# Attention outputs of two quads of heads in one group of 32 rows

**Profile.** The page is one execution under the profiler, slowest core; times in us unless marked ns, Lnnn a source line. Parts: engine busy times, 40 slices in busy tenths (PEclk is TensorE's granted clock), DMA queues, the critical chain, the costliest instruction groups (busy, mean ns, idle before and its releaser), DMA issues.

```text
span 335.1 us, 8355 instructions
## 1 busy us (share of the span) xinstructions
PE 307.1 (92%) x3219; PEld 245.8 (73%) x3228; DVE 217.5 (65%) x492; ACT 153.5 (46%) x277; POOL 112.4 (34%) x214
## 2 busy tenths in 40 slices
PE   5794988998999989999989999999999999999995
PEld 1573776775878757777776776778877889888885
DVE  1541757878798956956878865767486645845522
ACT  2131134353643476477284568647535653525120
POOL 5493111126730680591591332415232300201000
PEclk9997899999999999999999999999999999999999
DMA  4523977413420150042051372504462001101221
GB/s 145 152 64 102 323 123 176 112 38 79 125 65 4 28 162 3 3 127 65 4 147 43 82 223 79 159 4 114 111 177 48 4 32 53 46 0 33 83 75 63
DMA packets 34751, 29.14 MB, mean 87 GB/s; under 512 B 4680, under 2 KB 33264, under 8 KB 34712
## 3 DMA queue, kind: packets, MB, share of 16 engines
q1 hardware_dynamic: 34344, 28.44, 31.1%
q10 hardware_dynamic: 368, 0.16, 0.2%
HBM read 9.48 MB, written 2.12 MB: 35 GB/s over the span
## 4 chain that ended last, share of the span: by engine, by line
PE 67%; POOL 11%; DVE 6%; DMA 6%; issue 5%; SPq 2%; ACT 1%; ACTq 0%; POOLq 0%; DVEq 0%
PE m_ps L1261 11%; PE m_ps L1381 7%; PE o_ps L1360 6%; PE o_ps L1207 6%; PE t_ps L1327 5%; PE m_ps L1268 5%; PE s_ps L1289 5%; DMA q_st<-max_t 4%; PE m_ps L1394 3%; PE s_ps L1298 2%; PE m_ps L1420 2%; POOL swapped L822 2%; POOL k_st L749 2%; PE m_ps L1373 2%; PE m_ps L1411 2%
## 5 line engine op out<-in xcount | busy, mean ns | idle before, releaser
L925 ACT ACTIVATE prob<-t_ps,lift 128x512 f32<-128x512 f32 x128 | 83.3, 684 | 50.8 <-DVE t_ps L1090 20.4
L1082 DVE TENSOR_REDUCE neg_max<-s_ps 128x2 f32<-128x512 f32 x96 | 62.3, 680 | 19.7 <-PE s_ps L1289 19.4
L1207 PE MATMUL o_ps<-idle_bf 128*128 128x104 bf16 x734 | 55.7, 211 | 0.0
L1207 PEld LDWEIGHTS o_ps<-idle_bf 128*128 128x128 bf16 x734 | 45.4, 99 | 7.4 <-issue 2.1
L1261 PE MATMUL m_ps<-xn,w_sb 128*128 128x256 f32 x192 | 45.9, 383 | 0.8 <-issue 0.8
L1289 PE MATMUL s_ps<-k_st,q_st 96*128 96x256 bf16 x192 | 35.6, 277 | 7.2 <-issue 7.0
L1261 PEld LDWEIGHTS m_ps<-xn,w_sb 128*128 128x128 f32 x192 | 34.8, 190 | 5.3 <-issue 0.9
L1327 PE MATMUL t_ps<-q_st,k_st 98*128 98x256 bf16 x192 | 34.3, 273 | 1.9 <-DMA q_st<-max_t 1.8
L1360 PE MATMUL o_ps<-prob,v_sb 128*32 128x256 f32 (+2 forms) x768 | 35.6, 312 | 0.2
L1381 PE MATMUL m_ps<-o_ch,w_out_sb 128*128 128x256 f32 x128 | 29.4, 383 | 0.0
L816 POOL TENSOR_TENSOR o_turned<-o_turned,inv_sum 128x128 f32<-128x128 f32 x40 | 16.0, 402 | 35.4 <-DVE inv_sum L1099 34.7
(11 more groups left out here) (114 smaller groups left out, 475.7 us busy)
## 6 DMA issues: line engine op xcount, KB each, us to landing
q_st<-high SPq DMA_DIRECT2D x24, 128.0 KB, 2.4
k_st<-high SPq DMA_DIRECT2D x24, 128.0 KB, 2.4
w_sb<-in_w SPq DMA_DIRECT2D x3, 768.0 KB, 5.3
bias_kq<-bias_dram SPq DMA_DIRECT2D x2, 1024.0 KB, 7.7
q_st<-mid SPq DMA_DIRECT2D x16, 128.0 KB, 2.4
k_st<-mid SPq DMA_DIRECT2D x16, 128.0 KB, 2.4
x_in<-in_x SPq DMA_DIRECT2D x4, 256.0 KB, 3.1
bias_qk<-bias_bf_dram SPq DMA_DIRECT2D x2, 512.0 KB, 4.6
```

Source lines behind the costliest of these rows:

```text
L925: nc.scalar.activation(prob[(n - 1) % NPROB][:], t_ps[(n - 1) % 2][:, :], ACT.Exp, scale=SCALE, bias=lift[:]).then_inc(exp_done, 1)
L1082: v.tensor_reduce(out=neg_max[turn_of(u) % 2][:, :, j], in_=s_ps[(n - 1) % 2][:, :].rearrange("p (q k) -> p q k", q=2), axis=AX.X, op=ALU. ...
L1207: mm(o_ps[(quad - 1) % 2][:, 512 - FILL_COLS:512], idle_bf[:], idle_bf[:, 0:FILL_COLS], start=False, stop=True, skip_group_check=True)
```

**Timings so far.**

| | before |
|---|---|
| time, median of 3 | 336.05 us (335.15 to 336.15) |
| time of the profiled execution | 336.85 us |
| its span in the trace | 335.1 us |
| TensorE matmul (PE) busy | 307.1 us, 92% |
| TensorE weight load (PEld) busy | 245.8 us, 73% |
| VectorE (DVE) busy | 217.5 us, 65% |
| ScalarE (ACT) busy | 153.5 us, 46% |
| GpSimd (POOL) busy | 112.4 us, 34% |
| chain that ended last | PE 67%, POOL 11%, DVE 6%, DMA 6%, issue 5% |

**Computes.**

```python
x = x + L0(gn(x))  # 8 heads of 16: over the 16 x 16 axes of the channel-wise image
x = x + L1(gn(x))  # 16 heads of 16, 256 tokens, rope
x = x + L2(gn(x))  # 16 heads of 16, each chunk of tokens sees itself and the chunk before
x = x + L3(gn(x))  # attention along rows and along columns
...
# L0
out = jnp.einsum('bhnm,bhmd->bhnd', attn, v)
out = out.transpose(0, 1, 3, 2)
out = jnp.einsum('bhft,ch->bcft', out, w_out)
# L1 (L2 likewise, without a bias)
o = jnp.einsum('bhqk,bhkd->bhqd', attn, v)
o = o.transpose(0, 2, 1, 3).reshape(b, h, w, HEADS * HEAD_DIM)
return o @ w_out + b_out
```

**Change tried.** A turn back takes the outputs of two quads. GpSimd's scaling writes the 16 rows of a head of the first quad into the first half of a group of 32 and those of the second quad into the second half, in a new pair of buffers `o_pair`. One transposition then turns both, and the output product takes two row tiles instead of four (layer 0: one instead of two). The output weights are loaded in that row order, by 8 transfers for each of layers 1 and 2 instead of 4, and need no zero rows; layer 0's expanded weights are built in one operation instead of two. The scaling waits until the `o_pair` that it writes has been turned, and the next transposition to tokens waits for the scaling instead of for the turn back.

The tables TIMES, LAGS and FILLS are replaced as a whole, so the order of all items of all engines differs too. The entries of FILLS sum to 734 before and to 752 after; those of unit 7 and later to 97 and 111. Of these tables the diff shows a few lines.

```diff
-        "delta_out": np.tile(np.eye(QROWS, D, dtype=f), (QUAD, 1)),
...
             quad = (j - LAG) // per_quad
-            out += [("values", u, quad), ("normalise", u, quad), ("turn_back", u, quad)]
+            out += [("values", u, quad), ("normalise", u, quad)]
+            if quad % 2:
+                out.append(("turn_back", u, quad // 2))
...
-    "turn_back": {0: [1304.91, 1342.3], 1: [2451.54, 2522.08], 2: [2895.6, 3106.72], 3: [3576.37, 3776.61],
-        4: [4263.84, 4421.81, 4563.9, 5074.87], 5: [5226.37, 5339.46, 5555.81, 6098.11],
...
+    "turn_back": {0: [1969.67], 1: [3435.67], 2: [4395.7], 3: [5330.98], 4: [6208.85, 7275.19], 5: [7657.87, 9093.73],
+        6: [10056.07, 10460.3], 7: [11669.82, 12305.27], 8: [13422.85, 13744.72], 9: [14591.35, 14820.02],
...
-    "out": {0: [1507.05], 1: [2582.1], 2: [3198.07], 3: [4227.04], 4: [5110.14], 5: [6341.75], 6: [7561.32],
-        7: [8676.18], 8: [9461.77], 9: [10094.09], 10: [11207.73], 11: [12045.91]},
...
+    "out": {0: [2071.63], 1: [3571.61], 2: [4521.5], 3: [5649.13], 4: [7321.45], 5: [9265.53], 6: [10917.75],
+        7: [12573.51], 8: [13908.56], 9: [14892.66], 10: [15804.77], 11: [17363.68]},
...
-    "tensor": {"values": 1.453},
...
+    "tensor": {"values": 49.608},
...
-    ("gn_mean", 2): 3, ("proj", 1, "xr"): 6, ("proj", 1, "qk"): 20, ("proj", 1, "v"): 7, ("scores", 0, 0): 18,
...
+    ("proj", 1, "xr"): 6, ("gn_mean", 2): 3, ("proj", 1, "qk"): 20, ("proj", 1, "v"): 1, ("scores", 0, 0): 11,
...
+    ("scores", 6, 15): 2, ("out", 5): 1, ("exp", 6, 6): 5, ("exp", 6, 7): 4, ("scores", 7, 0): 5, ("scores", 7, 2): 9,
+    ("exp", 6, 8): 1, ("scores", 7, 5): 2, ("scores", 7, 6): 4, ("exp", 6, 10): 2, ("scores", 7, 7): 2,
+    ("values", 6, 3): 1, ("out", 6): 1, ("exp", 7, 5): 1, ("gn_mean", 10): 3, ("exp", 8, 1): 1, ("maxrows", 8, 1): 6,
+    ("exp", 9, 3): 1, ("scores", 10, 1): 1, ("scores", 10, 4): 6, ("scores", 10, 5): 2, ("gn_mean", 12): 5,
+    ("scores", 10, 6): 4, ("exp", 10, 0): 1, ("values", 10, 0): 2, ("exp", 10, 3): 3, ("exp", 10, 4): 11,
+    ("exp", 10, 7): 1, ("values", 10, 2): 3, ("maxrows", 11, 1): 2, ("exp", 11, 2): 1, ("axial_scores", 12): 2,
+    ("proj", 14, "k"): 1, ("out", 11): 1, ("gn_mean", 15): 10, ("axial_rows", 13): 4, ("proj", 15, "k"): 2,
+    ("axial_cols", 15): 1,
...
-        w_out_rep = sb("w_out_rep", [P, 2, IMG])
+        w_out_rep = sb("w_out_rep", [P, IMG])
         w_in_big = sb("w_in_big", [P, TT, 8, D])
-        w_out_big = sb("w_out_big", [P, 2, IMG, D])
+        w_out_big = sb("w_out_big", [P, IMG, D])
         w_qk_sb = sb("w_qk_sb", [P, 2 * P])
         w1_sb = sb("w1_sb", [P, CT, 3 * C])
-        w1_out_sb = sb("w1_out_sb", [P, 16 // QUAD, C])
+        w1_out_sb = sb("w1_out_sb", [P, CT, C])
         w2_sb = sb("w2_sb", [P, CT, 3 * C])
-        w2_out_sb = sb("w2_out_sb", [P, 16 // QUAD, C])
+        w2_out_sb = sb("w2_out_sb", [P, CT, C])
...
         o_turned = [sb(f"o_turned{i}", [P, TOK // QROWS, QROWS]) for i in range(2)]
         inv_sum = [sb(f"inv_sum{i}", [P, TOK // QROWS, 1]) for i in range(2)]
-        o_ch = [sb(f"o_ch{i}", [P, 16 // QUAD, TOK]) for i in range(2)]
+        o_pair = [sb(f"o_pair{i}", [P, TOK // QROWS, 2, D]) for i in range(2)]
+        o_ch = [sb(f"o_ch{i}", [P, CT, TOK]) for i in range(2)]
...
+        n_back = count("turn_back")
...
-        N_FILLS = 3 + 2 * NSTACK + 5
+        N_FILLS = 3 + 2 * NSTACK + 3
...
-            for quad in range(2):
-                src = bass.AP(w_out0.tensor, quad * QUAD * IMG, [[IMG, QUAD], [0, QROWS], [1, IMG]])
-                sp.dma_start(w_out_rep[:, quad, :], src).then_inc(w_out_loaded, 16)
-            sp.dma_start(delta_out[:], delta_out_d).then_inc(w_out_loaded, 16)
+            for g in range(QUAD):
+                src = bass.AP(w_out0.tensor, g * IMG, [[QUAD * IMG, 2], [0, D], [1, IMG]])
+                sp.dma_start(w_out_rep[g * QROWS:(g + 1) * QROWS], src).then_inc(w_out_loaded, 16)
...
             def by_quad(dst, w):
 
-                return tuple((dst[g * QROWS:g * QROWS + D], bass.AP(w.tensor, g * D * C, [[C, D], [QUAD * D * C, 16 // QUAD], [1, C]]))
-                             for g in range(QUAD))
+                return tuple((dst[g * QROWS:(g + 1) * QROWS, m, :],
+                              bass.AP(w.tensor, (2 * m * QUAD + g) * D * C, [[QUAD * D * C, 2], [C, D], [1, C]]))
+                             for m in range(CT) for g in range(QUAD))
...
-            for_stack[NSTACK - 1] += [(w1_out_sb[:], 0.0), (w2_out_sb[:], 0.0), (block_rows[:], 0.0), (block_rows[:, 0, 0:CHUNK], OFF_BLOCK),
+            for_stack[NSTACK - 1] += [(block_rows[:], 0.0), (block_rows[:, 0, 0:CHUNK], OFF_BLOCK),
...
                     token, inv = o_turned[(n - 1) % 2], inv_sum[(n - 1) % 2]
                     pool.wait_ge(inv_done, n)
-                    pool.tensor_tensor(token[:, :, 0:D], token[:, :, 0:D], inv[:].broadcast_to([P, TOK // QROWS, D]),
-                                       ALU.mult).then_inc(o_scaled, 1)
+                    if n > 4:
+                        pool.wait_ge(o_ch_done, (n - 3) // 2)
+                    pool.tensor_tensor(o_pair[(n - 1) // 2 % 2][:, :, (n - 1) % 2, :], token[:, :, 0:D],
+                                       inv[:].broadcast_to([P, TOK // QROWS, D]), ALU.mult).then_inc(o_scaled, 1)
...
-                dve.wait_ge(w_out_loaded, 16 * 3)
-                for quad in range(2):
-                    v.tensor_tensor(w_out_big[:, quad], w_out_rep[:, quad, :].unsqueeze(2).broadcast_to([P, IMG, D]),
-                                    delta_out[:].unsqueeze(1).broadcast_to([P, IMG, D]), ALU.mult).then_inc(big_done, 1)
+                dve.wait_ge(w_out_loaded, 16 * 4)
+                v.tensor_tensor(w_out_big[:], w_out_rep[:].unsqueeze(2).broadcast_to([P, IMG, D]),
+                                delta[:].unsqueeze(1).broadcast_to([P, IMG, D]), ALU.mult).then_inc(big_done, 1)
...
-                    dve.wait_ge(l1_loaded, 16 * 8)
+                    dve.wait_ge(l1_loaded, 16 * 12)
...
                     quad, n = item[2], n_norm[item]
                     dve.wait_ge(values_done, n_values[("values", u, quad)])
                     if n > 2:
-                        dve.wait_ge(o_ch_done, n - 2)
+                        dve.wait_ge(o_scaled, n - 2)
                     token, inv = o_turned[(n - 1) % 2], inv_sum[(n - 1) % 2]
                     v.transpose(token[:].rearrange("p c r -> p (c r)"), o_ps[(n - 1) % 2][:, 0:TOK]).then_inc(o_free, 1)
                     dve.wait_ge(o_free, n)
                     v.reciprocal(inv[:], token[:, :, D:D + 1]).then_inc(inv_done, 1)
                 if kind == "turn_back":
-                    quad, n = item[2], n_norm[("normalise",) + item[1:]]
-                    dve.wait_ge(o_scaled, n)
-                    if quad == 0 and turn_of(u) >= 2:
+                    m, n = item[2], n_back[item]
+                    dve.wait_ge(o_scaled, 2 * n)
+                    if m == 0 and turn_of(u) >= 2:
                         dve.wait_ge(misc_ready, misc_filled(("out", stacked_before(u, 2))))
-                    v.transpose(o_ch[turn_of(u) % 2][:, quad, :], o_turned[(n - 1) % 2][:].rearrange("p c r -> p (c r)"))\
+                    v.transpose(o_ch[turn_of(u) % 2][:, m, :], o_pair[(n - 1) % 2][:].rearrange("p c s d -> p (c s d)"))\
                      .then_inc(o_ch_done, 1)
...
-                        pe.wait_ge((None, l1_loaded, l2_loaded, l3_loaded)[la], 16 * (0, 8, 5, 8)[la])
+                        pe.wait_ge((None, l1_loaded, l2_loaded, l3_loaded)[la], 16 * (0, 12, 9, 8)[la])
...
                 if kind == "out":
                     if u == 0:
-                        pe.wait_ge(big_done, 4)
-                    pe.wait_ge(o_ch_done, n_norm[("normalise", u, quads(u) - 1)])
+                        pe.wait_ge(big_done, 3)
+                    pe.wait_ge(o_ch_done, n_back[("turn_back", u, quads(u) // 2 - 1)])
                     o = o_ch[turn_of(u) % 2]
                     for ct in range(CT):
                         dst = bank[:, ct * TOK:(ct + 1) * TOK]
                         if la == 0:
-                            for quad in range(quads(u)):
-                                mm(dst, o[:, quad, ct * P:(ct + 1) * P],
-                                   w_out_big[:, quad].rearrange("p c f -> p (c f)"), start=quad == 0, stop=quad == 1)
+                            mm(dst, o[:, 0, ct * P:(ct + 1) * P], w_out_big[:].rearrange("p c f -> p (c f)"),
+                               start=True, stop=True)
                             for t in range(TT):
                                 ins = mm(dst[:, t * P:(t + 1) * P], x_in[b][:, t, ct * P:(ct + 1) * P], ident[:],
                                          start=False, stop=True, skip_group_check=True)
                         else:
                             w = (None, w1_out_sb, w2_out_sb)[la]
-                            for quad in range(quads(u)):
```

(138 more changed lines are left out.)

**Predicted.** Up to 180 us waits between engines set the pace, from 180 to 320 us TensorE is the bound. -11.1 - 1.5 + 1.1 + 2 = -9.5 us takes 336.05 to 326.5 us, range 321 to 332.5.

**Outcome.** Run time went down by 4.8%.

| | before | changed |
|---|---|---|
| time, median | 335.69 us (335.15 to 336.15, 4 runs) | 319.47 us (318.25 to 320.71, 4 runs) |
| ratio, 95% interval | | 0.9517 (0.9476 to 0.9558) |
| span in the trace | 335.1 us | 316.3 us |
| PE busy / not busy in the span, as recorded | 307.1 / 28.0 us | 293.3 / 23.0 us |
| DVE busy | 217.5 us | 210.3 us |

The kernel became 16.2 us faster, 4.8%. I had forecast 9.5 us and at most 15. The two traced executions are further apart than the medians: 336.85 us before, above its median, and 318.25 us, the fastest of the changed kernel's four. So what the traces show adds up to the difference of their spans, 18.8 us, and not to 16.2.

The account below looks back on a forecast made before the run.

Parts of the forecast that it names:

- the late output products: Six of eight output items, after 180 us where TensorE is the bound: 11.1 of 22.21 us busy time go, nearly all on the path.
- the early products and the turns back: Before 180 us, 7.8 us leaves TensorE where it is not the bound; VectorE loses 8.7 us; 1 to 2 us reach the end.
- the new order: Reordering of all items by the new tables: +1.1 us for idle products and +2 us for reordering and waits for VectorE.
- The reading of the rows: From 180 to 320 us TensorE is busy 136.21 of 140 us, with 7.7 us of idle products left, so it is the bound.
- more idle products: From unit 7 on, where TensorE is the bound, 111 idle products instead of 97: 14 more at 76 ns, +1.1 us.
- new waits: Everything else is reordered, and TensorE with less work waits more often for VectorE, busy 90.77 of the 140 us: +2 us.
- The risk on the other side: New order opens 3 us waits around each of twelve units' stages, more than products give back: about 339 us; 0.08 for slower.
- The size of the removed work: The change halves the output products; one output item before it is 16 passes in 3.54 us.

**Why the prediction was too small.**

The change took 16.2 us, 335.7 to 319.5 us; 9.5 us had been forecast. The main cause of the measured outcome is the TensorE work that the pairing removes, 17.1 us of output products by their groups, together with the new tables (order, lags and idle products), without which less than half of the gain comes out. All four combinations of the two were measured:

| | tables of before | new tables |
|---|---|---|
| two quads apart | 335.7 us | 334.5 us |
| two quads paired | 328.9 us | 319.5 us |

The pairing is worth 7 us in the old tables and 15.0 us in the new ones. The new tables are worth 1.2 us on the old work and 9.4 us on the paired work. So neither part can be given the 16.2 us: about half of them, 8 us, is there only when both are changed.

- **What failed, in one sum.** The forecast had -11.1 us for the late output products and +1.6 us for all the rest: -1.5 for the early products and the turns back, +1.1 and +2 for the new order. The late products came out as forecast; the rest came to about -5 us instead of +1.6. Two steps are behind that, and since the two parts of the change work only together, no run divides the 6.7 us between them.
- **The late products, forecast -11.1 us: right in the new tables.** With only the output products of the last six of the twelve units (two images of layer 1, all of layer 2) done twice, the changed kernel took 330.8 us, 11.3 us more. The reading of the rows (TensorE busy for 136 of 140 us, hardly any idle products) held.
- **The early products and the turns back, forecast together -1.5 us: the first step that failed.** I read the first 180 us, in which 48 us of TensorE's 160 us were idle products, as a stretch in which waits set the pace and products are hidden. With the output products of the first six units (layer 0 and two images of layer 1) done twice the changed kernel took 327.1 us: 7.6 us more for 7.5 us of added busy time. With the turns back, VectorE's second transpositions, done twice it took 322.2 us, 2.7 us more. By these prices the term could have been as much as -10 us; since the three doublings add up to 21.6 us and the whole pairing gives 15.0 us in the same tables, they are an upper bound. That there are idle products does not mean that TensorE has time to spare: as I read it, each stands at a fixed place in TensorE's program, so that a real product put between them pushes all that follows. No run took idle products out to make room for real ones, so this reason is argued and not shown.
- **In the old tables the early products gave nothing, as the reading had it.** The pairing with all old tables brought layer 0's last output product to 132.2 us from 128.8 us, later and not sooner, and gained only behind it, 10.7 us. But the forecast had no term for the clock: TensorE spent 14 us at 1.2 GHz instead of 6.8 us in the first 80 us, which can have cost up to 3.6 us. So it stays open whether waits hid these products or the lower clock took back what they gave.
- **The new order, forecast +1.1 us for more idle products and +2 us for new waits: the second step that failed, with the wrong sign.** Measured were -1.2 us on the old work and -9.4 us on the paired work. I priced 14 of the 18 additional idle products as cost. On the paired work in the new order the old table of idle products, 734 of them, made 327.1 us, the new one, 752, 319.5 us. 7.6 us hang on that table, and as it has more products and not fewer, on where they stand. Where TensorE waited more often after the pairing, it was with the old tables: its time not busy in the span was 30.7 us there, against 23.0 us in the changed kernel. (The kernel before shows 28.0 us; nine products of 0.40 us are missing from its trace, so some 24.4 us are real.)
- **The risk on the other side, 339 us by an order that fits the chip less well, did not come.** The new tables on the old work were 0.9967 of the kernel before (0.994 to 0.9994).
- **Range.** 321 to 332.5 us left out the case in which the first part counts in full, which is 326.5 - 6.1 = 320.4 us already with the early products alone (7.6 us in place of the 1.5). It also left out any gain from the tables.

The size of the removed work itself was read rightly. All these passes run over 128 rows; one in which half of the rows carry weight zero took 29.4 / 128 = 0.230 us, one with all rows in use 15.7 / 64 = 0.245 us. So filling the empty half of the rows halves the number of passes at nearly the same price of each. The Trainium skill ("TensorE: Matmul & The Clock Gate", Why this matters for your kernels) has a single product over 32 rows take the same time as one over 128; no run here has these products over fewer rows.

What stays open: how the places of the idle products make 7.6 us. The clock explains at most 1.7 us of it, by 3.4 us more at 1.2 GHz; one execution with the old table and a higher mean clock (0.995) than any of the changed kernel's still took 324.6 us. In the traces the old table is 5.3 us behind already at layer 0's last output product, with one wait for a transfer 1.3 us longer before it; no run moved single entries of the table.
